# Attention outputs computed with features on partitions and repeated reciprocal key masses

**Trace summary.** How to read it: one execution, slowest core, us unless ns; L and a number is a source line. 1 busy time by engine, 2 the same in 40 slices (tenths; PEclk the granted TensorE clock), 3 DMA queues, 4 the chain that set the end, 5 groups by cost and what they waited for, 6 DMA issues and landing times.

```text
span 987.1 us, 17715 instructions
## 1 busy us (share of the span) xinstructions
PE 786.0 (80%) x7146; PEld 653.8 (66%) x7146; DVE 624.4 (63%) x1383; ACT 644.7 (65%) x690; POOL 496.9 (50%) x433
## 2 busy tenths in 40 slices
PE   4979573681498989887988889888888898889688
PEld 3844232470386868786778778766877686778587
DVE  0577632452686598559756965786578658856652
ACT  0233111589977987897789778967895898779120
POOL 3353313593575457537655665566466552734021
PEclk9989775786589999999999899999999999989779
DMA  9910002010002001100110011001000100000000
GB/s 295 367 67 1 0 11 78 21 33 0 1 2 65 1 30 32 34 1 30 33 34 1 29 34 33 1 30 35 31 1 29 34 1 29 8 26 1 29 1 28
DMA packets 23425, 37.41 MB, mean 38 GB/s; under 512 B 1408, under 2 KB 20480, under 8 KB 23216
## 3 DMA queue, kind: packets, MB, share of 16 engines
q1 hardware_dynamic: 21344, 29.40, 9.0%
q0 software_dynamic: 2000, 6.88, 2.1%
HBM read 30.57 MB, written 10.75 MB: 42 GB/s over the span
## 4 chain that ended last, share of the span: by engine, by line
PE 39%; DVE 25%; ACT 14%; issue 4%; DVEq 1%; POOL 1%; DMA 0%; SPq 0%; ACTq 0%; POOLq 0%
PE ps L1426 11%; DVE key_mass L1242 6%; DVE scores L1208 5%; PE ps L1342 5%; PE ps L1487 4%; PE ps L1444 4%; PE ps L1361 4%; ACT scores L1064 3%; DVE stats L1156 3%; PE ps L1467 3%; ACT scores L1067 3%; PE ps L1390 2%; PE ps L1457 2%; ACT scores L1085 2%; ACT scores L1082 2%
## 5 line engine op out<-in xcount | busy, mean ns | idle before, releaser
L945 POOL TENSOR_TENSOR scores<-ln_one_plus_cos,scores 82x1312 f32<-82x1312 f32 x64 | 190.4, 2986 | 64.8 <-DVE h_in L1193 42.5
L1242 DVE TENSOR_REDUCE key_mass<-scores 82x16 f32<-82x1312 f32 x64 | 94.9, 1482 | 32.5 <-ACT scores L1085 32.5
L938 POOL TENSOR_TENSOR v_weighted<-v_weighted 82x256 f32<-82x256 f32 x64 | 39.1, 611 | 142.1 <-DVE v_weighted L1245 142.0
L1208 DVE TENSOR_SCALAR scores<-ps 82x1312 f32<-82x1312 f32 x64 | 96.4, 1506 | 18.1 <-PE ps L1361 17.8
L1426 PE MATMUL ps<-x2T,w_gate_up 128*128 128x328 f32 x384 | 94.7, 328 | 15.1 <-DVE oT L1224 11.3
L1224 DVE TENSOR_TENSOR oT<-ps,oT 128x328 f32<-128x328 f32 x96 | 47.6, 496 | 88.1 <-ACT oT L1076 87.3
L1361 PE MATMUL ps<-qT,kT 32*82 32x164 f32 x1024 | 60.2, 356 | 44.9 <-DVE scores L1208 43.0
L1426 PE MATMUL ps<-x2T_lo,w_gate_up 128*128 128x328 f32 x384 | 90.8, 318 | 5.4 <-DVE x2T_lo L1186 5.4
L960 POOL CAST hidden_high<-oT 128x328 fp32r<-128x328 f32 x64 | 29.3, 457 | 128.7 <-DVE oT L1228 128.7
L1426 PE MATMUL ps<-x2T,w_gate_up_lo 128*128 128x328 f32 x384 | 90.6, 317 | 0.0
L1033 ACT ACTIVATE ln_one_plus_cos<-scores 82x1312 f32<-82x1312 f32 x64 | 82.4, 1288 | 7.8 <-POOL scores L945 6.2
(11 more groups left out here) (210 smaller groups left out, 2058.9 us busy)
## 6 DMA issues: line engine op xcount, KB each, us to landing
h_in<-tokens SPq DMA_DIRECT2D x8, 640.0 KB, 4.3
h_bias<-tokens SPq DMA_DIRECT2D x8, 640.0 KB, 4.4
out<-h SPq DMA_DIRECT2D x8, 640.0 KB, 3.4
tokens<-in_txt SPq DMA_DIRECT2D x1, 4928.0 KB, 38.8
patches<-in_patches SPq DMA_DIRECT2D x1, 2304.0 KB, 23.8
patches<-in_patches SPq DMA_DIRECT2D x1, 1536.0 KB, 17.4
h_in<-tokens SPq DMA_DIRECT2D x8, 128.0 KB, 4.3
h_bias<-tokens SPq DMA_DIRECT2D x8, 128.0 KB, 4.4
```

The costliest lines, as they stand in the source:

```text
L945: pool.tensor_tensor(sc[0:S, s, :], lnp[0:S, s % 2, :], sc[0:S, s, :], ALU.subtract).then_inc(x_ready, 1)
L1208: dve.tensor_scalar(sc[0:S, s, :].rearrange("p (b n) -> p b n", b=4), ps[0:S, 0:4, 0:2 * PAIR], -1.0 + COS_EPS, 1.0 - COS_EPS, ALU.max, AL ...
L1242: dve.tensor_reduce(mass[0:S, k % 2, at], sc[0:S, 2 * k + i, :].rearrange("p (h q) -> p h q", q=S), AX.X, ALU.add).then_inc(mass_ready, 1)
```

**Starting point.**

| what | before |
|---|---|
| time, median of 3 runs | 992.36 us (983.23 to 996.57) |
| profiled execution: its own time / span | 989.07 / 987.1 us |
| TensorE matmul busy | 786.0 us (80%), 7146 instructions |
| VectorE busy | 624.4 us (63%), 1383 instructions |
| ScalarE busy | 644.7 us (65%), 690 instructions |
| GpSimd busy | 496.9 us (50%), 433 instructions |
| chain that ended last, by engine | TensorE 39%, VectorE 25%, ScalarE 14% |
| chain, key-mass sums on VectorE (line 1242) | 6% |
| chain, clipping on VectorE (line 1208) | 5% |

**Task.**

```python
q, k = l2norm(heads(q)), l2norm(heads(k))
cos = einsum("bhsd,bhtd->bhst", q, k)
a = (1 + arccos(clip(cos, -1 + 1e-7, 1 - 1e-7))) ** -3.2
k_tilde = n_r ** -1 * a * n_c ** -1        # n_r, n_c: sums of a over keys and over queries
probs = k_tilde / maximum(k_tilde.sum(-1), 1e-12)
out = einsum("bhst,bhtd->bhsd", probs, v)  # then out @ w_out.T + b_out
```

**Patch.** Values lie in blocks of 48 columns for a pair of heads: 16 values, 16 zeros, 16 values. A block read from its start or its middle is a 32-column weight with one head's values and zeros for the other, so that two accumulating products place both heads of a pair on 32 partitions, features on partitions, as the output projection wants them. A second array of the same form holds the reciprocal key masses, each repeated 16 times; products with it give the sums, repeated over the features. VectorE then takes the reciprocal of the sums (128 x 164) and multiplies into `oT`. The transposes and copies between are gone. Key masses are computed one sequence at a time, two ahead of their use. In the first bodies, VectorE takes over the normalising, every second difference and the raw query and key projections, and the first scores alternate between two sets of PSUM banks.

```diff
-        VD = HD + 1; VS = 32; VW = (NH - 1) * VD + VS
+        VS = 2 * HD; VW = NH // 2 * 3 * HD; KEYS = 3
...
 def key_mass(it, s):                       # VectorE
     dve.tensor_reduce(place, sc[0:S, s, :] ..., AX.X, ALU.add)
-    dve.reciprocal(vw[0:S, 2 * k + i, :, HD], mass[0:S, k % 2, at]).then_inc(rm_ready, 1)
+    dve.reciprocal(key_rec[0:S, s % KEYS, :, 0:3:2, :], place.rearrange("p (h e) -> p h e", e=2).unsqueeze(3
+                   ).to_broadcast([S, NH // 2, 2, HD])).then_inc(rm_ready, 1)
...
 def scale_values(it, s):                   # GpSimd
-    pool.tensor_tensor(vw[..., 0:HD], vw[..., 0:HD], vw[..., HD:VD].to_broadcast([S, NH, HD]), ALU.mult)
+    pool.tensor_tensor(vw[0:S, s, :, 0:3:2, :], vw[0:S, s, :, 0:3:2, :],
+                       key_rec[0:S, s % KEYS, :, 0:3:2, :], ALU.mult).then_inc(vw_ready, 1)
...
 def weighted(it, s, before, now):          # TensorE
-    for h in range(NH):
-        i = h % 4
-        last = pe.matmul(ps[VS * i:VS * (i + 1), b, (h // 4) * S:(h // 4 + 1) * S],
-                         vw_all[0:S, s, h * VD:h * VD + VS], sc[0:S, s, h * S:(h + 1) * S], start=True, stop=True)
+    for part, ready in ((1, rm_ready), (0, vw_ready)):
+        pe.wait_ge(ready, it * G + s + 1)
+        for c in range(CK):
+            for e in range(2):
+                for i in range(4):
+                    pair = 4 * c + i
+                    h, at = 2 * pair + e, (part * CK + c) * S
+                    lhs = key_all[0:S, s % KEYS] if part else vw_all[0:S, s]
+                    e0 = 3 * HD * pair + HD * e
+                    last = pe.matmul(ps[VS * i:VS * (i + 1), b, at:at + S], lhs[:, e0:e0 + VS],
+                                     sc[0:S, s, h * S:(h + 1) * S], start=(e == 0), stop=(e == 1))
...
-def turn_back(...), turn_o(...)            # TensorE: 4 + 4 transposes
-def weighted_out(...), out_turned(...)     # copies on VectorE and ScalarE
...
 def head_out(it, s):                       # VectorE
-    dve.tensor_scalar(osum[0:S, s % 2, :], pv[:, :, HD], 1e-12, None, ALU.max)
-    dve.reciprocal(osum[0:S, s % 2, :], osum[0:S, s % 2, :])
-    dve.tensor_tensor(o[0:S, s % 4, :] ..., pv[:, :, 0:HD], osum ... .to_broadcast([S, NH, HD]), ALU.mult)
+    dve.reciprocal(orec[:, s % 2, :], pv[:, CK * S:2 * CK * S]).then_inc(orec_ready, 1)
+    dve.wait_ge(orec_ready, it * G + s + 1)
+    dve.scalar_tensor_tensor(out=oT[:, :, s * S:(s + 1) * S], in0=orec ..., scalar=1e12,
+                             in1=pv[:, 0:CK * S] ..., op0=ALU.min, op1=ALU.mult).then_inc(oT_ready, 1)
...
 def body(it, before, now):                 # VectorE
+    if out_:
+        key_mass(it, 1)
+    first = now == {2}
+    second = score and proj and not out_
+    if first:
+        moments1(it + 2)
+        normalise1(it + 2)
     for s in range(G):
-        if out_ and s in OUT_ON_DVE:
-            weighted_out(it, s)
         if score:
             clip(it + 1, s)
+            if second and s in (3, 5, 7):
+                first_difference(s - 2)
         if out_ and s:
             head_out(it, s - 1)
...
-        if out_ and s in MASS_AT:
-            key_mass(it, MASS_AT[s])
+        if out_ and s + MASS_AHEAD < G:
+            key_mass(it, s + MASS_AHEAD)
...
+    if second:
+        first_difference(G - 1)
+        normalise1(it + 2)
...
+    if second:
+        for u in range(8):
+            qk_raw(it + 2, u)
```

More of the change, by code:

```diff
@@ L49 @@
 SC = NH * S
-VD = HD + 1
-VS = 32
-VW = (NH - 1) * VD + VS
+VS = 2 * HD
+VW = NH // 2 * 3 * HD
+KEYS = 3
 COS_EPS = 1e-7
@@ L766, in transformer @@
         sq, sig = by_unit, by_unit
[L767 to L770, removed]
+        inv = sb("inv_norms", 2, HALF)
+        vw_all, key_all = sb("v_weighted", G, VW), sb("key_rec", KEYS, VW)
+        vw, key_rec = (x[:].rearrange("p s (h e d) -> p s h e d", e=3, d=HD) for x in (vw_all, key_all))
         sc = sb("scores", G, SC)
@@ L773, in transformer @@
         mass = sb("key_mass", 2, 2 * NH)
-        osum = sb("o_sum", 2, NH)
-        o = sb("o", 4, C)
+        orec = inv[:, :, 0:CK * S]
         hid = sb("hidden", HK - SPLIT, TG)
@@ L794, in transformer @@
         ln_ready, x_ready = sem("ln_ready"), sem("x_ready")
+        first_odd_ready = sem("first_odd_ready")
         tanh_ready, atan_ready = sem("tanh_ready"), sem("atan_ready")
@@ L797, in transformer @@
         mass_ready, rm_ready, vw_ready = sem("mass_ready"), sem("rm_ready"), sem("vw_ready")
-        pv_done, outT_ready, out_tr = sem("pv_done"), sem("outT_ready"), sem("out_tr")
-        osum_ready, orec_ready, o_ready = sem("osum_ready"), sem("orec_ready"), sem("o_ready")
+        pv_done = sem("pv_done")
+        orec_ready = sem("orec_ready")
         pad_ready = sem("pad_ready")
-        o_tr = sem("o_tr")
         oT_ready = sem("oT_ready")
@@ L825, in transformer @@
         POWERS_AT = {2: 3}
-        MASS_AT = {0: 1, 1: 2, 3: 3}
+        MASS_AHEAD = 2
         MOMENTS1_AT = 7
@@ L829, in transformer @@
         K_AT = {1: (4, 5), 2: (6, 7)}
-        OUT_ON_DVE = {0, 1, 2, 3}
-        LAST_AT = 3
-        TURNED_AT = {4: 0, 6: 1, 7: 2, G + 1: 3}
+        SCALE_AT = {0: (4, 5), 1: (6,), 2: (7,)}
         V_AT = {4: (0,), 5: (1,), 6: (2,), 7: (3,)}
@@ L835, in transformer @@
         JOBS = []
[L836 to L842, removed]
+        for s in range(-1, G):
+            if s >= 0:
+                JOBS.append(("pv", s, 0, oT_ready, G, s))
             JOBS += [("down", t, -1, y_ready, NR, t) for t in DOWN_AT.get(s, ())]
@@ L871, in bank, with score_bank, values_at @@
             return ps[0:rows, b, c:c + n]
+        def score_bank(g, s):
+            return 4 * (s % 2) if g == 0 else 0
+        def values_at(it, s):
+            if it < 0:
+                return range(4) if s == G - 1 else ()
+            return V_AT.get(s, ())
         def low_count(g, u):
@@ L930, in _, with scale_values @@
         def _(pool):
[L932 to L940, removed]
+            pool.memset(vw_all[:], 0.0).then_inc(pad_ready, 1)
+            pool.memset(key_all[:], 0.0).then_inc(pad_ready, 1)
+            def scale_values(it, s):
+                pool.wait_ge(rm_ready, it * G + s + 1)
+                pool.tensor_tensor(vw[0:S, s, :, 0:3:2, :], vw[0:S, s, :, 0:3:2, :],
+                                   key_rec[0:S, s % KEYS, :, 0:3:2, :], ALU.mult).then_inc(vw_ready, 1)
             def difference(g, s):
                 pool.wait_ge(ln_ready, g * G + s + 1)
-                pool.tensor_tensor(sc[0:S, s, :], lnp[0:S, s % 2, :], sc[0:S, s, :], ALU.subtract).then_inc(x_ready, 1)
+                pool.tensor_tensor(sc[0:S, s, :], lnp[0:S, s % 2, :], sc[0:S, s, :], ALU.subtract
+                                   ).then_inc(x_ready, 1 if g else 2)
             def q_heads(g, u):
@@ L979, in body @@
             def body(it, before, now):
-                out_, score, proj = 0 in now, 1 in now, 2 in now
+                out_, score, proj = 0 in now, 1 in now, 0 in now and 2 in now
+                if out_ and it:
+                    add_bias(it)
                 if out_:
+                    scale_values(it, 0)
+                    scale_values(it, 1)
+                if it == 0:
                     add_bias(it)
-                    scale_values(it, 0)
                 if proj:
@@ L986, in body @@
                 if out_:
-                    scale_values(it, 1)
+                    scale_values(it, 2)
                 if proj:
                     normalise1(it + 2, range(3, NR))
[L990 to L993, removed]
+                if score and not out_:
+                    for s in range(0, G, 2):
+                        difference(it + 1, s)
                 if out_:
                     scale_values(it, 3)
-                if score:
-                    for s in range(1, G - 1):
+                for s in range(G):
+                    if score and out_:
+                        if s == G - 1:
+                            pool.wait_ge(x2_ready, (it + 1) * NR)
                         difference(it + 1, s)
                     if out_:
-                        pool.wait_ge(x2_ready, (it + 1) * NR)
-                    difference(it + 1, G - 1)
+                        for n in SCALE_AT.get(s, ()):
+                            scale_values(it, n)
                 for u in range(4 if 2 in now else 0):
@@ L1030, in logs @@
                 act.wait_ge(clip_ready, it * 2 * G + 2 * s + 2)
-                if s >= 2:
+                if s >= 2 and it:
                     act.wait_ge(x_ready, it * G + s - 1)
+                elif s >= 2 and s % 2:
+                    act.wait_ge(first_odd_ready, s // 2)
+                elif s >= 2:
+                    act.wait_ge(x_ready, s)
                 act.activation(lnp[0:S, s % 2, :], sc[0:S, s, :], ACT.Ln, bias=1.0)
@@ L1063, in angle @@
                     act.wait_ge(x_ready, g * G + 2 * k + 2)
+                    if g == 0:
+                        act.wait_ge(first_odd_ready, k + 1)
```

(150 more changed lines are left out.)

**Outcome.** Slower: a run takes 9.7% more time than it did.

| what | before | after |
|---|---|---|
| time, median of 4 runs | 992.99 us (983.23 to 996.57) | 1087.91 us (1085.46 to 1090.34) |
| after / before | | 1.097, 95% interval 1.089 to 1.106 |
| profiled span | 987.1 us | 1083.8 us |
| TensorE matmul busy | 786.0 us, 7146 instructions | 851.2 us, 8810 |
| VectorE busy | 624.4 us | 768.5 us |

The account below looks back on a forecast made before the run. The prediction took VectorE to bound the attention part of each full round. From 992 us, +96 for eight rounds and -15 for the start-up gave 1073 us, range 1035 to 1105.

Parts of the forecast that it names:

- The price of a column: VectorE's reciprocals: 16 columns take 251 ns, 64 take 541 ns, so 6.04 ns a column; products add 1.0 a column.
- The sizes forecast: Attention part, VectorE: reciprocals of 256 columns 1.71 us and 164 columns 1.15 us; the 164-column product about 0.32 us.
- The limit: Attention part of a full round: VectorE, busy 38.68 of 44.70 us, is the limit; the change adds 15 us a round.
- The term that was mis-sized: Attention part: gaps of 6 us, a shorter tail and hidden waits give back 3 us a round.
- +12: Each of eight rounds: +15 us on VectorE less 3 us given back, so +12 x 8 = +96 us.
- TensorE was called about even: TensorE's work: twice the weighted products but no transposes, so about even, with no term in the sum.
- The start-up: Start-up of 100.90 us: gets shorter as work moves to the idle VectorE, perhaps -15 us.
- The other side: Wide reciprocals near 1.0 ns a column: VectorE loses 2 us a round, kernel near 960 us; chance of faster 0.09.

**Why the prediction was right.**

The forecast was slower, 1073 us in a range of 1035 to 1105, and 1087.9 us was measured.

**The main cause** is the price of VectorE's wide reciprocals in the attention part of a round (from its first key-mass sum to the first copy of the next turned input), where VectorE is the limit. Each sequence now has one of 256 columns (1.749 us) and one of 164 (1.162 us), where there were two of 16 columns (0.25 us each). With the first made narrow and copied (0.249 + 0.317 us) the changed kernel took 1021.0 instead of 1087.9 us; with the second also replaced, by a maximum of 0.315 us that leaves out the division by the sums, it took 973.6 us, less than the 988.4 of the kernel before beside it. The other way round, one reciprocal of 256 columns for each sequence, added to the kernel before and used by nobody, made 988.4 into 1099.1 us.

**The price of a column** was read from two small reciprocals in the kernel before, 251 ns for 16 columns and 541 ns for 64, so 6.04 ns a column. It held at four times the width: from 16 to 256 columns it is (1749 - 251) / 240 = 6.24 ns. The sizes forecast, 1.71 us (1.70 by the line itself) and 1.15, came out at 1.749 and 1.162, the product's 0.32 at 0.326. The Trainium skill, page "VectorE: DVE Perf Modes", section "First, the fixed hardware budget", says that the reciprocal runs as an iterative divide with a repeat count of 8. The page gives no price for a column. A repeated step fits the trace in that a reciprocal of 256 columns took 1.749 us and a copy of 256 columns 0.317. If a column took 8 cycles at the 0.96 GHz that the page's section "Specifications" gives, it would be 8.3 ns, an estimate; the measured 6.24 ns is shorter.

**The limit** was named rightly: VectorE's added work, +15 us a round as forecast and +15.5 as measured, made the attention part 14.3 us longer, and the rest of the round stayed at 50.0 us.

**The term that was mis-sized** is the one that gave back 3 us of each round through gaps, a shorter tail and hidden waits. VectorE's idle time in the part went from 6.04 to 4.82 us, so only 1.2 us came back. Most of that idle time was waiting for TensorE, 5.2 us before (3.0, 1.5 and 0.7 in the lines below, from the kernel before: who waited for whom, total, times, longest in us) and still 4.1 after; the wait for ScalarE ends where the part begins:

```profile
DVE h L1279 <- PE ps L1487: 3.0, 5, 1.5
DVE key_mass L1242 <- ACT scores L1085: 1.9, 1, 1.9
DVE scores L1208 <- PE ps L1361: 1.5, 2, 0.8
DVE v_weighted L1201 <- PE ps L1342: 0.7, 1, 0.7
```

The wait for the scores even grew, from 1.5 to 2.4 us. Their products ran slower, at a granted clock that fell from 0.96 to 0.74 in the part; that this held the waits up is read from the trace and not shown by a run of its own. With half of the weighted products left out, the waits for TensorE fell to 2.3 us, the part from 59.2 to 57.2 and the kernel to 1068.2 us. Eight rounds at +14.3 instead of +12 are +18 us; of the 2.3 us a round, 1.8 are this term, and 0.5 are VectorE's work, 15.5 us for 15.

**TensorE was called about even**, with twice the weighted products and no transposes, and put at nothing in the sum. That held without the wide reciprocals: the part then took 43.7 and 44.7 us with all products, against 44.85 before. In the changed kernel, where TensorE waits longer for VectorE and its clock falls, the doubled products cost some 20 us, which halving them gave back.

**The start-up** was forecast at -15 us and fell from 100.9 to 81.7, by 19.2 us, with normalising, half of the first differences and the raw projections on VectorE. That this is due to the moved work, and not to the two sets of PSUM banks for the first scores, is argued; no run undid either alone. So +114 in the rounds and -19 at the start make the 95 us. The two misses, +18 in the rounds and -4 at the start, partly cancel: that the time came out only 15 us from the forecast is in a small part luck.

**The other side**, a faster kernel near 960 us, asked for wide reciprocals near 1.0 ns a column. Both wide ones refute it. Its gain of 2 us a round on VectorE was loosely worked out, too: from 251 ns at 16 columns, 1.0 ns a column gives 0.8 us, and some 970 us for the kernel (an estimate).

**What to carry to other kernels.**

Price an operation by its own kind: from two widths of the same operation in the trace take the cost of a column, and do it before a small result is repeated across features. Repeat after the costly operation and not before: 16 reciprocals and a copy of 256 columns cost a third of 256 reciprocals. On an engine that limits its part, count added work in full, or nearly: 112 us of reciprocals added to the kernel before made it 111 us longer, although VectorE was idle for 6 of the part's 45 us, since 5 of those 6 were waits for TensorE.

**What the runs showed of the hardware.**

The reciprocal's price of about 6.2 ns a column was the same from SBUF, with 16 sums each read 16 times (82 partitions, 256 columns, 1.749 us), and from PSUM on 128 partitions (164 columns, 1.162 us, where the line through 16 and 256 columns gives 1.175).

A longer wait for VectorE also lowers TensorE's clock: its granted clock in the attention part went from 0.96 to 0.74 with the change and to 0.80 and 0.85 with only a VectorE instruction added to the kernel before, and back to 0.92 and 0.96 when the wide reciprocals were gone. After a wait of 5.04 us sixteen products took 1.32 us at a granted clock of 0.50, the lower of the two levels (1.2 and 2.4 GHz), against 0.80 us at 0.96, near the upper one. What the lower clock costs by itself no run separates: where only the VectorE instruction was added, the part grew by 13.1 and 14.0 us for 13.0 us of VectorE's work. The Trainium skill, page "TensorE: Matmul & The Clock Gate", section "HAM oscillation — how this bites in real kernels", describes a kernel whose matmuls lose the clock because they come in bursts with waits for DMA between. The rows agree that waits between bursts lower the clock, 0.96 against 0.74; here the waits are for VectorE.
